# Reordered opening and attention stages of a fused transformer layer, with the last output sub-tile stored in two column halves

## The chip, the cores and the metric

The kernel runs on the 8 cores of one Trainium2 chip. Every core works on its own share of the 128 graphs, 16 graphs of 64 nodes, with its own copy of all weights; the cores exchange nothing. The metric is the device time of one execution in microseconds, that of the slowest core, as the median of the runs. TensorE multiplies and transposes, VectorE, ScalarE and GpSimd work on rows of 128 partitions, and SyncE only starts transfers. The engines run side by side and are ordered by semaphores that the kernel sets and awaits by hand.

## The reference

One pre-norm attention layer over 128 graphs of 64 nodes, hidden size 512, 8 heads of 64, with an adjacency mask per graph, and a GELU feed-forward part of 2048, all float32:

```python
def _layernorm(x, g, b, eps=1e-05):
    mu = jnp.mean(x, axis=-1, keepdims=True)
    var = jnp.var(x, axis=-1, keepdims=True)
    return (x - mu) * jax.lax.rsqrt(var + eps) * g + b
nx = _layernorm(x, ln1_g, ln1_b)
q = (nx @ Wq + bq).reshape(B, S, HEADS, HEAD_DIM)
k = (nx @ Wk + bk).reshape(B, S, HEADS, HEAD_DIM)
v = (nx @ Wv + bv).reshape(B, S, HEADS, HEAD_DIM)
scores = jnp.einsum('bqhd,bkhd->bhqk', q, k) / np.sqrt(HEAD_DIM)
scores = jnp.where(adj_mask[:, None, :, :], scores, NEG)
attn = jax.nn.softmax(scores, axis=-1)
out = jnp.einsum('bhqk,bkhd->bqhd', attn, v).reshape(B, S, H)
x = x + (out @ Wo + bo)
nx = _layernorm(x, ln2_g, ln2_b)
mlp = jax.nn.gelu(nx @ W1 + b1, approximate=False) @ W2 + b2
return x + mlp
```

## The kernel before

A core has 1024 tokens: 2 tiles of 512, each of 4 sub-tiles of 128 rows, so sub-tiles 0 to 7 (`SUBS` = 8). The first norm numbers them 0 to 7 and the second norm 8 to 15.

Every large product is made of three products in a rounded float32 form: each operand is cut into a high part (a rounding copy) and a low part (the original less the high part), and high x low, high x high and low x high are added up in PSUM (`three`, L843 to L847; `first_v`, L886, and the first `hidden`, L972, do the same in passes). So each weight chunk of 128 rows, each transposed sub-tile and each attention output needs a high part, made by ScalarE (`cut_hi`, L437; `hi_zT`, L459; `out_o`, L491), and a low part, made by GpSimd (`cut_lo`, L360) or VectorE (`cut_lo`, L671; `lo_zT`, L666; `lo_o`, L703). Which weight chunks VectorE cuts stands in `DVE_CHUNKS` (L250).

For one sub-tile of a norm the way is: statistics (`row_stats`, L634), variance (`mean_and_variance`, L642), the factor by GpSimd (`norm_power`, L355), `normalise` (L649), four transposes on TensorE (`turn`, L908), scaling by gain and shift on ScalarE (`full_zT`, L443; for sub-tile 0 on VectorE, L657), then `hi_zT` and `lo_zT`.

Each engine follows one hand-written list, and a step at the head of a list holds all behind it. TensorE's list (from L1024) is: warm-up products; transposes of sub-tiles 0 and 1; the v units of tile 0 (`first_v`), in which `turn_next_at` sets the product ahead of which the transposes of the next sub-tile stand; q and k units of tile 0 with the transposes of sub-tiles 4 to 7 between; the units of tile 1 mixed with the attention of sub-tiles 0 to 3 (`scores`, `transpose_probs`, `attend`, `project_out`) and the transposes of the second norm; the first hidden units with the attention of sub-tiles 4 to 7; and then the long stretch of hidden and down products to the end. The last down products are ordered so that three sub-tiles are complete first and the fourth last (L1093). `finish` (L734) adds the result to the rows, and SyncE stores each sub-tile (L341 to L344).

The transposes of sub-tiles 8 to 11 all go to one PSUM tensor, and each waits for the scaling of the one before (L913 to L915). VectorE's list in the attention stretch is the loop from L783; ScalarE's is the loop from L564.

## Time and profile before

| | us |
|---|---|
| median of 3 runs | 311.71 |
| lowest, highest run | 311.38, 311.81 |
| the profiled execution | 311.15 |
| its span, slowest core (core 1) | 309.4 |
| spans of its eight cores | 305.8 to 309.4 |

The profile is of one execution. A span runs from the first to the last instruction of a core; the execution's own time is 1.75 us more than the span of its slowest core. In a timeline each row has the start, the duration, the engine and line, the operation and its tiles, the number of instructions merged into it, and in brackets how long the engine had stood still before and for whom. The ends of TensorE's products are modelled, as they are pipelined; the distance of two starts is the better measure. The granted clock is 1.00 at TensorE's full 2.4 GHz and 0.50 at 1.2 GHz.

### The profile page before, as it was taken

What the parts mean: (1) busy time and instruction counts of PE and PEld (TensorE: products, weight loads), DVE (VectorE), ACT (ScalarE), POOL (GpSimd) and SP (SyncE); (2) the same over time, 40 slices, a digit from 0 to 9 for tenths busy, and PEclk for the clock granted to TensorE, in tenths of its full rate; (3) what the DMA queues carried; (4) which work ended last, traced back from release to release, by engine and by line L of the source; (5) the groups of instructions that cost most, each with busy time, mean ns of one, the idle gap of its engine ahead of it and who ended that gap; (6) DMA issues with size and microseconds to landing.
All of it is one profiled execution on the core that took longest, in us unless ns stands there. A gap on an engine that the chain in (4) does not pass through costs nothing.

```text
span 309.4 us, 5105 instructions; the slowest of 8 cores (305.8 to 309.4 us)
## 1 busy us (share of the span) xinstructions
PE 297.9 (96%) x1789; PEld 242.5 (78%) x1789; DVE 136.7 (44%) x232; ACT 114.6 (37%) x224; POOL 105.4 (34%) x93
## 2 busy tenths in 40 slices
PE   7899999999996999999999999999999999999995
PEld 6767887777784868777888888888888888888884
DVE  3847613567563547562785222554331211212123
ACT  2677379233464355553953112532101010010100
POOL 2626954970061006949599313700000000000000
PEclk9999999999999899999999999999999999999999
DMA  6999100013030053050470000000030000000003
GB/s 159 283 285 223 56 3 0 0 23 117 2 127 13 0 177 96 2 136 2 140 203 0 0 2 0 1 0 2 13 124 2 0 0 0 2 0 0 2 0 137
DMA packets 9737, 18.05 MB, mean 58 GB/s; under 512 B 1000, under 2 KB 1136, under 8 KB 9712
## 3 DMA queue, kind: packets, MB, share of 16 engines
q1 hardware_dynamic: 9696, 17.71, 19.6%
q8 instruction: 15, 0.25, 0.3%
q14 instruction: 10, 0.08, 0.1%
q10 hardware_dynamic: 16, 0.00, 0.0%
HBM read 15.62 MB, written 2.10 MB: 57 GB/s over the span
## 4 chain that ended last, share of the span: by engine, by line
PE 87%; ACT 6%; issue 2%; DVE 2%; DMA 1%; POOL 0%; ACTq 0%; DVEq 0%; POOLq 0%
PE ps_unit L845 17%; PE ps_unit L847 16%; PE ps_unit L846 16%; PE ps_o L845 5%; PE ps_o L847 5%; PE ps_o L846 5%; ACT zT_full L456 3%; PE ps_unit L904 3%; PE ps_pair L845 2%; PE ps_pair L847 2%; PE ps_pT L845 2%; PE ps_pT L847 2%; PE ps_pair L846 2%; PE ps_pT L846 2%; PE ps_unit L988 2%
## 5 line engine op out<-in xcount | busy, mean ns | idle before, releaser
L729 DVE CAST h_hi<-h 128x512 fp32r<-128x512 f32 x32 | 16.2, 505 | 92.7 <-PE ps_o L847 91.2
L364 POOL TENSOR_TENSOR w_lo<-w_raw,w_hi 128x512 fp32r<-128x512 f32 x32 | 43.9, 1392 | 38.9 <-ACT w_hi L441 38.8
L515 ACT ACTIVATE h<-ps_unit,cols_sb 128x512 f32<-128x512 f32 x24 | 16.5, 690 | 107.6 <-PE ps_unit L847 101.6
L845 PE MATMUL ps_unit<-yT_lo,w_hi 128*128 128x512 f32 x120 | 47.6, 397 | 0.0
L847 PE MATMUL ps_unit<-yT_hi,w_lo 128*128 128x512 f32 x120 | 46.8, 390 | 0.0
L846 PE MATMUL ps_unit<-yT_hi,w_hi 128*128 128x512 f32 x120 | 46.7, 389 | 0.0
L731 DVE TENSOR_TENSOR h_lo<-h,h_hi 128x512 fp32r<-128x512 f32 x32 | 26.7, 833 | 3.3
L847 PEld LDWEIGHTS ps_unit<-yT_hi,w_lo 128*128 128x128 f32 x120 | 22.5, 188 | 4.8
L845 PEld LDWEIGHTS ps_unit<-yT_lo,w_hi 128*128 128x128 f32 x120 | 22.5, 188 | 4.9
L846 PEld LDWEIGHTS ps_unit<-yT_hi,w_hi 128*128 128x128 f32 x120 | 22.5, 188 | 4.5
L845 PE MATMUL ps_o<-w_lo,h_hi 128*128 128x512 f32 x64 | 24.9, 389 | 0.0
L847 PE MATMUL ps_o<-w_hi,h_lo 128*128 128x512 f32 x64 | 24.9, 389 | 0.0
L846 PE MATMUL ps_o<-w_hi,h_hi 128*128 128x512 f32 x64 | 24.9, 389 | 0.0
L358 POOL TENSOR_TENSOR rstd<-var_eps,neg_half 128x1 f32<-128x1 f32 x16 | 10.2, 642 | 38.3 <-DVE var_eps L647 38.3
L441 ACT ACTIVATE w_hi<-w_raw 128x512 fp32r<-128x512 f32 x32 | 18.8, 625 | 0.0
L845 PE MATMUL ps_unit<-wo_lo,oT_hi 128*128 128x512 f32 x32 | 13.3, 414 | 2.4 <-DVE oT_lo L707 2.4
L847 PEld LDWEIGHTS ps_o<-w_hi,h_lo 128*128 128x128 f32 x64 | 12.0, 188 | 2.6
L845 PEld LDWEIGHTS ps_o<-w_lo,h_hi 128*128 128x128 f32 x64 | 12.0, 188 | 2.5
L846 PEld LDWEIGHTS ps_o<-w_hi,h_hi 128*128 128x128 f32 x64 | 12.0, 188 | 2.5
L456 ACT ACTIVATE yT_full<-ps_zT,cols_sb 128x128 f32<-128x128 f32 x24 | 9.1, 463 | 13.1 <-PE ps_zT L917 13.1
L845 PE MATMUL ps_unit<-zT_lo,wk_hi 128*128 128x512 f32 x32 | 13.2, 413 | 0.0
L640 DVE BATCH_NORM_STATS2 stats<-rows 128x6 f32<-128x512 f32 x16 | 11.0, 690 | 4.8 <-DMA rows<-x 4.0
(123 smaller groups left out, 596.3 us busy)
## 6 DMA issues: line engine op xcount, KB each, us to landing
w_raw<-W SPq DMA_DIRECT2D x16, 256.0 KB, 4.8
w_raw<-W SPq DMA_DIRECT2D x4, 1024.0 KB, 5.4
rows<-x SPq DMA_DIRECT2D x8, 256.0 KB, 10.3
out<-rows SPq DMA_DIRECT2D x8, 256.0 KB, 2.2
wv_raw<-Wv SPq DMA_DIRECT2D x4, 256.0 KB, 6.1
wq_raw<-Wq SPq DMA_DIRECT2D x4, 256.0 KB, 11.5
wk_raw<-Wk SPq DMA_DIRECT2D x4, 256.0 KB, 12.0
wo_raw<-Wo SPq DMA_DIRECT2D x1, 1024.0 KB, 15.4
```

The source lines that it names most:

```text
L358: pool.tensor_tensor(rstd[:, m, :], var_eps[:, m, :], neg_half[:, :], ALU.pow).then_inc(rstd_ready, 1)
L364: pool.tensor_tensor(lo, raw, hi.bitcast(FP32), ALU.subtract).then_inc(w_ready_pool, 1)
L441: act.activation(hi, raw, ACT.Copy).then_inc(w_hi_ready, 1)
L456: act.activation(full[:, c, :], turned(m)[:, c, :], ACT.Identity, bias=beta_col[:, c:c + 1], scale=g_col[:, c:c + 1]).then_inc(zT_full_rea ...
L515: act.activation(h[:, q % RING, :], ps_unit[BANK["hidden", q]][:, :], ACT.Gelu, bias=b1_col[:, q % FC:q % FC + 1])\
L640: dve.bn_stats(stats[:, m, :], rows[:, m % SUBS, :]).then_inc(stats_ready, 1)
L729: dve.tensor_copy(h_hi[:, q % 2, :], h[:, q % RING, :]).then_inc(h_hi_ready, 1)
L731: dve.tensor_tensor(h_lo[:, q % 2, :], h[:, q % RING, :], h_hi[:, q % 2, :].bitcast(FP32), ALU.subtract)\
L845: pe.matmul(ps, lhs_hi, rhs_lo, start=start, stop=False)
L846: pe.matmul(ps, lhs_hi, rhs_hi, start=False, stop=False)
L847: return pe.matmul(ps, lhs_lo, rhs_hi, start=False, stop=stop)
L904: ins = pe.matmul(ps_unit[t % 2][:, :], (zT_hi, zT_lo)[lhs][0][:, c, own], wv[rhs][:, c, :], start=k == 0, stop=k == len(products) - 1)
```

## The change

It moves steps in the lists of four engines and splits the last store; no arithmetic is added or dropped.

- Opening: VectorE normalises sub-tile 1 ahead of the scaling of sub-tile 0, takes the statistics of sub-tile 3 ahead of the normalisation of sub-tile 2, and cuts the last chunk of Wv behind that. GpSimd gives the factor of sub-tile 2 ahead of its third chunk. The second chunk of Wq goes from GpSimd to VectorE. ScalarE scales and rounds sub-tiles 2 and 3 ahead of the first chunk of Wq. TensorE transposes sub-tile 2 in v sub-tile 0 and sub-tile 3 in v sub-tile 1.
- Attention: the probability transposes of sub-tiles 2 and 3 stand ahead of the transposes of sub-tiles 8 and 9; ScalarE copies the former first; VectorE makes the low parts of attention output 3 ahead of those of sub-tile 9; the transposes of sub-tile 11 stand ahead of the last unit, not inside it.
- End: the last sub-tile is added in two halves of 256 columns, the first stored by SyncE and the second by ScalarE.

```diff
-        DVE_CHUNKS = (V_CHUNK + KC - 1, Q_CHUNK + KC - 1)
+        DVE_CHUNKS = (V_CHUNK + KC - 1, Q_CHUNK + 1, Q_CHUNK + KC - 1)
@@ SyncE
-            for n in range(SUBS):
+            for n in range(SUBS - 1):
                 sp.wait_ge(out_ready, n + 1)
                 sp.dma_start(out_v[n, :, :], rows[:, n, :]).then_inc(out_stored, 16)
+            sp.wait_ge(out_ready, SUBS)
+            sp.dma_start(out_v[SUBS - 1, :, 0:HALF], rows[:, SUBS - 1, 0:HALF]).then_inc(out_stored, 16)
@@ GpSimd
             norm_power(1)
             cut_lo(V_CHUNK)
             cut_lo(V_CHUNK + 1)
+            norm_power(2)
             cut_lo(V_CHUNK + 2)
-            norm_power(2)
             norm_power(3)
             cut_lo(Q_CHUNK)
-            cut_lo(Q_CHUNK + 1)
             cut_lo(Q_CHUNK + 2)
@@ ScalarE
             out_unit(0, 0)
-            cut_hi(Q_CHUNK)
             full_zT(2)
             hi_zT(2)
+            full_zT(3)
             out_unit(0, 1)
-            full_zT(3)
             hi_zT(3)
+            cut_hi(Q_CHUNK)
             cut_hi(Q_CHUNK + 1)
@@ ScalarE
             for n in range(1, SL - 1):
+                out_pT(n)
                 if n > 1:
                     full_zT(SUBS + n - 2)
-                out_pT(n)
-                if n > 1:
                     hi_zT(SUBS + n - 2)
@@ ScalarE, at its end
+            act.wait_ge(out_ready, SUBS + 1)
+            act.dma_start(out_v[SUBS - 1, :, HALF:DIM], rows[:, SUBS - 1, HALF:DIM]).then_inc(last_half_stored, 16)
+            act.wait_ge(last_half_stored, 16)
@@ VectorE
             normalise(0)
             mean_and_variance(1)
+            normalise(1)
             full_zT0()
-            normalise(1)
             lo_zT(0)
             row_stats(2)
             mean_and_variance(2)
+            row_stats(3)
+            normalise(2)
+            mean_and_variance(3)
             cut_lo(V_CHUNK + KC - 1)
-            normalise(2)
+            normalise(3)
             lo_zT(1)
-            row_stats(3)
-            mean_and_variance(3)
-            normalise(3)
             lo_zT(2)
...
             lo_zT(3)
+            cut_lo(Q_CHUNK + 1)
             cut_lo(Q_CHUNK + KC - 1)
@@ VectorE
                 normalise(SUBS + n)
-                if n:
-                    lo_zT(SUBS + n - 1)
+                if n == 1:
+                    lo_zT(SUBS)
                 lo_o(n + 1)
+                if n == 2:
+                    lo_zT(SUBS + 1)
@@ VectorE, at its end
-            for t in range(SL):
+            for t in range(SL - 1):
                 finish(SL + t)
+            dve.wait_ge(acc_done, SUBS)
+            dve.wait_ge(b2_added, SUBS)
+            for half in (slice(0, HALF), slice(HALF, DIM)):
+                dve.tensor_tensor(rows[:, SUBS - 1, half], ps_acc[SL - 1][:, half], rows[:, SUBS - 1, half],
+                                  ALU.add).then_inc(out_ready, 1)
@@ TensorE
-                        turn(t + 1)
+                        turn(t + 2)
@@ TensorE
-            for t, turn_next_at in enumerate((None, 4, 4, None)):
-                first_v(t, turn_next_at)
+            first_v(0, 10)
+            first_v(1, 8)
+            first_v(2)
+            first_v(3)
@@ TensorE
                 transpose_probs(n)
+                if n > 1:
+                    turn(SUBS + n - 2)
                 scores(n + 1)
...
                 project_out(n)
-                turn(SUBS + n - 1)
             transpose_probs(SL - 1)
+            turn(SUBS + SL - 3)
...
             unit(1, UNITS - 2)
-            unit(1, UNITS - 1, between=lambda: turn(SUBS + SL - 1), before_chunk=1)
+            turn(SUBS + SL - 1)
+            unit(1, UNITS - 1)
```

## Rows read from the trace of the kernel before

**Rows 1.** The page: TensorE's busy time, and the statistics among the groups.

```profile
PE 297.9 (96%) x1789; PEld 242.5 (78%) x1789; DVE 136.7 (44%) x232; ACT 114.6 (37%) x224; POOL 105.4 (34%) x93
...
L640 DVE BATCH_NORM_STATS2 stats<-rows 128x6 f32<-128x512 f32 x16 | 11.0, 690 | 4.8 <-DMA rows<-x 4.0
```

**Rows 2.** Span and mean granted clock of three cores.

```profile
core 1: 309.4 us, clock 0.994
...
core 4: 305.8 us, clock 0.998
core 5: 307.2 us, clock 1.000
```

**Rows 3.** Timeline of the opening, core 1: v products, ScalarE's scaling, first q product.

```profile
15.63 1.08 PE L904 MATMUL ps_unit<-wv_hi,zT_hi 128*128 128x512 f32 x4
...
17.25 1.51 ACT L456 ACTIVATE zT_full<-ps_zT,ln_cols 128x128 f32<-128x128 f32 x4 [0.19 <-PE ps_zT L917]
...
17.91 1.08 PE L904 MATMUL ps_unit<-wv_hi,zT_lo 128*128 128x512 f32 x4
...
19.62 1.17 PE L904 MATMUL ps_unit<-wv_hi,zT_hi 128*128 128x512 f32 x4 [0.64 <-ACT zT_hi L465]
...
26.55 0.39 PE L845 MATMUL ps_unit<-zT_lo,wq_hi 128*128 128x512 f32 x1
```

**Rows 4.** Timeline of TensorE near 96 us, core 1.

```profile
93.19 0.69 PE L957 MATMUL ps_o<-probsT,v 64*64 64x64 f32 x32 [0.34 <-ACT probsT L489]
...
95.76 0.39 PE L847 MATMUL ps_unit<-wv_hi,zT_lo 128*128 128x512 f32 x1
98.55 0.47 PE L845 MATMUL ps_unit<-wo_lo,oT_hi 128*128 128x512 f32 x1 [2.41 <-DVE oT_lo L707]
```

**Rows 5.** Timelines of ScalarE and VectorE in the same stretch, core 1.

```profile
94.00 0.66 ACT L495 ACTIVATE oT_hi<-ps_o 128x256 fp32r<-128x256 f32 x2 [1.15 <-PE ps_o L957]
...
94.29 0.55 DVE L654 TENSOR_SCALAR z<-rows,moments,rstd 128x512 f32<-128x512 f32 x1 [0.80 <-POOL rstd L358]
...
97.50 0.75 DVE L707 TENSOR_TENSOR oT_lo<-ps_o,oT_hi 128x256 fp32r<-128x256 f32 x2
```

**Rows 6.** One stretch on core 1, then core 4: busy, granted clock third from last.

```profile
100.00:102.00 2.00, 2.00 (x6) 1.53 (x5) 0.00 (x0) 0.00 (x0) 0.00 (x0) 0.50 0.03 8
...
100.00:102.00 2.00, 2.00 (x40) 1.62 (x39) 1.69 (x5) 1.65 (x5) 0.00 (x0) 1.00 0.00 0
```

**Rows 7.** Timeline of TensorE at the first hidden unit, core 1.

```profile
110.84 1.17 PE L988 MATMUL ps_unit<-yT_hi,w_hi 128*128 128x512 f32 x4 [0.50 <-ACT yT_hi L465]
```

**Rows 8.** Timelines of GpSimd and VectorE in the opening, core 1.

```profile
10.81 2.51 POOL L364 TENSOR_TENSOR wv_lo<-wv_raw,wv_hi 128x512 fp32r<-128x512 f32 x2 [0.97 <-ACT wv_hi L441]
...
12.05 1.82 DVE L674 TENSOR_TENSOR wv_lo<-wv_raw,wv_hi 128x512 fp32r<-128x512 f32 x1
...
17.49 1.44 DVE L654 TENSOR_SCALAR z<-rows,moments,rstd 128x512 f32<-128x512 f32 x1 [0.80 <-POOL rstd L358]
```

**Rows 9.** Issues from 4.3 to 4.74 us, core 1: x, KB, us to landing.

```profile
rows<-x SPq DMA_DIRECT2D x1, 256.0 KB, 7.3
```

**Rows 10.** Timelines of TensorE in the opening: core 4 twice, then core 5.

```profile
13.95 1.08 PE L904 MATMUL ps_unit<-wv_hi,zT_hi 128*128 128x512 f32 x4
...
24.82 0.39 PE L845 MATMUL ps_unit<-zT_lo,wq_hi 128*128 128x512 f32 x1
...
26.09 0.39 PE L845 MATMUL ps_unit<-zT_lo,wq_hi 128*128 128x512 f32 x1
```

**Rows 11.** Timeline, core 1: ScalarE's one DMA issue, and the last addition.

```profile
1.05 0.53 ACTq L519 DMA_DIRECT2D ln_rows<-ln  x1
...
306.09 0.69 DVE L738 TENSOR_TENSOR rows<-ps_o,rows 128x512 f32<-128x512 f32 x1 [0.67 <-PE ps_o L847]
```

**Rows 12.** Stores of the output, core 1: issue in ns, landing in us.

```profile
L343 SPq DMA_DIRECT2D out<-rows x8: 332/333/343, 223.2 to 306.9; - x8
...
DMA to landing us min/median/max: 2.1/2.2/3.5
```

4 lines of the change are left out of this document (3 added, 1 removed).

## The prediction

> **What bounds the kernel now.** TensorE is busy 96% of the span [rows 1], so only a stretch in which it stands still, or works at its lower clock, can be won; everything else on the chain of waits is TensorE's own products. I read the list of waits for those stretches, then the timeline around each. The spans of the eight cores differ [rows 2]: core 1 is the slowest at 309.4 us, core 4 has 305.8 and core 5 has 307.2, and the result is that of the slowest, so each saving has to be counted for several cores. Three kinds of loss are seen on core 1.
>
> First, the opening. Products of the first v sub-tiles follow one another at 0.23 us (the group of four at 17.91 ends at about 18.83), but the next sub-tile starts at 19.62, held by ScalarE's rounding of the transposed rows, and the one after starts as late again (two such waits); the q products begin at 26.55 [rows 3]. That is twice 0.79 us. Because the transpose stands only four products into the sub-tile before, ScalarE's 1.51 us of scaling and the rounding behind it do not fit under the eight products left.
>
> Second, the stretch near 96 us. The last product of the unit starts at 95.76 and the fourth output projection at 98.55, held 2.41 us by VectorE's low parts of the attention output [rows 4]. ScalarE had given the high parts from 94.00 on, VectorE was free of its normalisation at 94.84, yet it took the low parts only at 97.50: it stood at the low parts of a transposed sub-tile whose high parts came later [rows 5]. Behind the stall the granted clock of core 1 is 0.50, its lower level of 1.2 GHz, while that of core 4 stays at 1.00 [rows 6]. From the first q product to the end core 1 takes 309.4 - 26.55 = 282.85 us and core 4 takes 305.8 - 24.82 = 280.98 [rows 2, 3, 10]; the 1.9 us between them are the price of the dip.
>
> Third, 0.50 us before the first hidden product at 110.84, held by ScalarE's rounding of the last sub-tile [rows 7].
>
> **The change, part by part.** *Middle.* No instruction is added. Low parts of the output go ahead of the wait for the rounding. The fourth probability transposes go ahead of the transposes of sub-tile 9 (0.44 us), so ScalarE copies them as much earlier, and the wait of 0.34 us in front of the attention product at 93.19 goes [rows 4]. The high parts then begin near 93.66 instead of 94.00 and end at 94.32; VectorE's normalisation still ends at 94.84 [rows 5], and it is now the later of the two. The pair takes 0.75, so the low parts are there at about 95.55; before, 0.30 us passed from their end (98.25) to the product (98.55). The projection starts at 95.85 and TensorE is free for it at 95.99 - 0.34 = 95.65, so a stall of 0.2 remains. Gain 98.55 - 95.85 = 2.7 us, the 0.34 included. With only 0.2 us of standing still the clock has no cause to fall, as it did not on the waits of 0.8 us in the opening, behind which the products keep their 0.23 us: another 1.9 us on the cores that had the dip. The wait that VectorE now has in front of the low parts of sub-tile 9 delays nothing near: those are read by the hidden units after 110 us.
>
> The transpose of sub-tile 11 moves from behind three products to in front of the unit, so ScalarE can begin some 0.5 us earlier relative to TensorE (behind its copy of the unit before). That pays off the 0.50 us in [rows 7]. If that copy takes it back, 0.1 remains; I take 0.5. Middle together: 2.7 + 1.9 + 0.5 = 5.1 on a core with a dip, 2.4 to 2.7 + 0.5, about 3.0, on one without.
>
> *Opening.* Normalisation of sub-tile 1 goes ahead of the scaling of sub-tile 0 on VectorE, which costs that scaling about 0.2 us, and lets the transposes of sub-tile 1 follow the warm-up at once. Sub-tiles 2 and 3 are normalised earlier and their transposes sit two products before the end of v sub-tile 0 and four before the end of v sub-tile 1. What pays for this is the last low part of Wv, which VectorE cuts: before, it runs from 12.05 to 13.87, over 1 us of it standing against GpSimd's two cuts of 10.81 to 13.32 [rows 8]. Now the statistics of sub-tile 3 (0.69 [rows 1]), the small steps between (about 0.45) and the normalisation of sub-tile 2 (0.55) stand in front of it, and that normalisation meets GpSimd's third cut just as sub-tile 3's did in the profile, where it took 1.44 us [rows 8] instead of the 0.55 of [rows 5]. Counting on: statistics of 2 and 3 end at 12.9 (the load of 3 is there by 11.7 [rows 9]); GpSimd gives the factor of 2 at 12.96 and starts its third cut (1.26 us) to 14.2; sub-tile 2 is normalised at 14.5; the low part of Wv is there at 15.5. The last product of v sub-tile 0, which ran at 15.4, now runs at 15.65, so sub-tile 1 begins at 15.9 instead of 15.63 [rows 3], with the transpose of sub-tile 2 already behind it. From there TensorE is nearly always the later one: twelve products of 0.23 and the transpose of sub-tile 3 give 19.1 for v sub-tile 2, for which ScalarE's high parts come at 18.95; twelve more give 21.85 (high parts 21.65) and twelve more 24.6. The q products start at 24.6 instead of 26.55: 1.9 us.
>
> Is something late next? ScalarE's first cut of Wq moves from 16.4 to 21.6 and the others follow; GpSimd's and VectorE's cuts in turn, one moved to VectorE, each held by the other engine's: the last is ready at 25.85, and the fourth group of three products wants it at 24.6 + 9 x 0.23 = 26.65. A margin of 0.8 us: cost zero, and up to 0.5 if a cut is held once more. The cuts of Wk stay behind them in order, and their products come 11 us later.
>
> Core 4, whose array was warm earlier, began its second v sub-tile at 13.95 and its q products at 24.82 [rows 10]. The same count gives 15.5 and 24.25 there: only 0.6 us, since the late part of Wv takes back what the two stalls give. Core 5 stands at 26.09 [rows 10], 1.1 to 1.3 us behind core 4 with its inputs and all that follows; it goes to 25.35, a gain of 0.75.
>
> At this place the Trainium skill speaks against the change. Its page "SBUF — State Buffer", section "SBUF: two separate sides", says that VectorE and GpSimd share a pair of ports that is locked for the full instruction and that the loser waits; by it every cut handed to VectorE beside a running GpSimd cut costs the latter's length, about what [rows 8] show, and were it to hold for both VectorE steps in front of Wv's last part the q products would start some 0.5 us later than in my count.
>
> *Tail.* The last addition of 0.69 us at 306.09 [rows 11] becomes two of 256 columns, about 0.38 each by the pair of 0.75 in [rows 5] (also 128x256 from the accumulator). The second half is therefore ready at 306.85, 0.07 later than before, and goes out by ScalarE's queue, whose only issue in the trace takes 0.53 us [rows 11] against SyncE's 0.33; stores, all of one size, land in 2.2 us at the median [rows 12]. No row shows one of half that size. If all of the 2.2 us were data, half the size would save 1.1; if none were, nothing; the later start and the slower issue cost 0.07 to 0.27. So -1.0 to +0.3. I take 0: a least landing of 2.1 against a median of 2.2, for stores alone and for stores that follow one another, looks like a delay and not like data.
>
> The Trainium skill's page "DMA: Bandwidth & Descriptors" (section "Anatomy of one DMA — SWDGE (gpsimd) path") has a fit of 2.0 us plus bytes over 436 GB/s for GpSimd's path, by which half the bytes would save an estimated 0.30 us, and its section "Issuing engines are not separate DMA queues" says a second issuing engine saves only issue time. By these the tail would gain about 0.2; the trace of before has no row for it.
>
> **The sum.** Core 1: 309.4 - 5.1 - 1.9 = 302.4. Core 4: 305.8 - 3.0 - 0.6 = 302.2. Core 5: 307.2 - 3.0 - 0.75 = 303.45, the slowest. So the slowest core goes from 309.4 to 303.5, 5.9 us. The profiled execution took 311.15, 1.75 more than its span, and comes to 305.25; the median of the runs, 311.71, is 0.56 above it, and comes to 305.8.
>
> **The rivals.** *Opening gives nothing (0.18).* TensorE now stands twice inside v sub-tile 0, near 13.3 to 14.6 (transpose of sub-tile 2) and again before the last product, about 1.4 us together. After the same stall the clock fell on core 1 and not on core 4 [rows 4, 6]; if it falls here on one core, the dip of 1.9 us is paid in the opening, less some 0.4 for which TensorE would wait anyway: 305.8 + 1.5 = 307.3. For it speaks that any of eight cores is enough; against it, that the work before and after is dense.
>
> *The clock still falls, or the projection still waits (0.09).* If the low parts are held by another step, or the clock dips elsewhere in the attention stretch, 1.9 to 2.7 us of the middle are not won: 305.8 + 2.7 = 308.5.
>
> *GpSimd does not stand in VectorE's way (0.05).* If VectorE wins both races in the opening, Wv's last part is ready 0.9 us earlier, and with 0.3 from the tail: 304.6.
>
> *The order change hides nothing on the slowest core (0.03).* The saved time is then waited for at the next semaphore (Wq's cuts, input of another sub-tile): 311.7.
>
> *Slower (0.04).* One mechanism: VectorE waits for the load of sub-tile 3 ahead of sub-tile 2 and of Wv's last part. All of layer one stands behind it in order. This load lands 7.3 us after an issue near 4.4 [rows 9], at 11.7, just ahead of the 12.2 at which its statistics could start. Each microsecond of landing beyond 12.2 costs one; it decides from 12.2 + 5.9 = 18.1 us on, and at 19, a load twice as slow as this one, the result is 305.8 + 6.8 = 312.6.
>
> The forecast has 0.61, from 305.0 to 306.9 with the tail's 0.3 and 0.5 for a held cut. The range goes down to 304.4 and up to 308.2, with the first rival and the lower one inside (0.84); the other three, 0.16, stay out. About 0.2% (0.6 us) can be told from no change: faster 0.61 + 0.18 + 0.09 + 0.05 = 0.93, same 0.03, slower 0.04.
>
> **What the profile would show.** Right: the gap in front of the fourth output projection under 0.4 us and the granted clock 1.00 through 100 us on all cores; no wait before the first hidden product; v sub-tiles 2 and 3 start without waiting for ScalarE; q products at 24.2 to 25.4; a wait of TensorE in v sub-tile 0 for VectorE or GpSimd. Wrong: the q products begin later than 26 on some core, a clock below 1.00 before 20 us or behind 96, a wait at the cuts of Wq, or a last store that lands over 3 us after the last addition.

## The result, and the profile after

| | before | after |
|---|---|---|
| median, us | 311.54 (4 runs) | 307.33 (4 runs) |
| lowest, highest | 310.76, 311.81 | 307.09, 308.69 |
| the profiled execution | 311.15 | 308.69 |
| its slowest core | core 1, 309.4 | core 5, 307.1 |

The ratio of the two is 0.9868, with a 95% interval of 0.983 to 0.9907: 4.2 us faster. The forecast was 305.8, so 1.5 us less was won than forecast. The record also has a fifth execution of the changed kernel, 306.14 us, outside these four; with it the median would be 307.11. In some executions one half of the chip runs at a lower clock throughout and the time is 5 to 13% longer; all medians here leave those out. The page of the changed kernel, three of its lines (span, TensorE's busy share, granted clock in 40 slices):

```profile
span 307.1 us, 5109 instructions; the slowest of 8 cores (303.1 to 307.1 us)
...
PE 297.5 (97%) x1789; PEld 242.0 (79%) x1789; DVE 137.8 (45%) x234; ACT 114.1 (37%) x224; POOL 104.4 (34%) x92
...
PEclk9979999999999999999999999999999999999998
```

Beside [rows 1] the busy time hardly differs, as no arithmetic was taken out. What is new is in the clock line: on this core the only low slice inside the work is in the opening, near 19 us (the very last one is the end of the span). The spans and mean clocks of the cores, which answer to [rows 2]:

```profile
core 1: 305.4 us, clock 0.986
...
core 4: 304.2 us, clock 1.000
core 5: 307.1 us, clock 0.991
core 6: 303.1 us, clock 1.000
```

Core 6 stands where the forecast put the middle of the field; core 5, which sets the time, is 4.0 us behind it.

**The attention stretch.** TensorE on core 6, which answers to [rows 4] and [rows 7]: the attention product, the last product of the unit, the first product of the fourth output projection, the last product before the hidden units, and the first of these.

```profile
90.59 0.69 PE L970 MATMUL ps_o<-probsT,v 64*64 64x64 f32 x32
...
93.16 0.39 PE L860 MATMUL ps_unit<-wv_hi,zT_lo 128*128 128x512 f32 x1
93.56 0.47 PE L858 MATMUL ps_unit<-wo_lo,oT_hi 128*128 128x512 f32 x1
...
103.40 0.39 PE L860 MATMUL ps_unit<-wv_hi,zT_lo 128*128 128x512 f32 x1
103.66 0.70 PE L1001 MATMUL ps_unit<-yT_hi,w_hi 128*128 128x512 f32 x2
```

The waits in front of the attention product and of the first hidden product are gone, and of the 2.41 us in front of the projection 0.17 are left: it starts 0.40 us after the product ahead of it, where the usual distance is 0.23. From the attention product to the projection it is 93.56 - 90.59 = 2.97 us, against 98.55 - 93.19 = 5.36 in [rows 4]; from there to the first hidden product 10.10, against 12.29 in [rows 4, 7]. VectorE's low parts stand directly before the projection and no longer behind the rounding of a sub-tile, and the stretch from 90 to 110 us has one clock on all eight cores, of which two stand here (the clock is third from last, as in [rows 6]):

```profile
92.89 0.41 DVE L712 TENSOR_TENSOR oT_lo<-ps_o,oT_hi 128x256 fp32r<-128x256 f32 x1
```

```profile
core 1: us, PE busy (x) PEld busy (x) DVE busy (x) ACT busy (x) POOL busy (x), PEclk, DMA share, GB/s
90.00:110.00 20.00, 19.98 (x183) 15.64 (x182) 10.61 (x21) 10.97 (x25) 4.29 (x5) 1.00 0.22 73
...
core 5: us, PE busy (x) PEld busy (x) DVE busy (x) ACT busy (x) POOL busy (x), PEclk, DMA share, GB/s
90.00:110.00 20.00, 19.98 (x152) 15.76 (x152) 11.75 (x22) 11.33 (x25) 5.87 (x6) 1.00 0.17 54
```

In the trace of before the same window has 0.91 on five of the eight cores, core 1 among them. The whole work between the opening and the end says the same: from the first q product to the last product of the kernel it is 277.2 us on the three cores of before that keep their clock and 278.8 to 279.0 on the five that do not, and 273.8 to 274.0 on all eight cores after. So the new middle is worth 3.3 us on a core without the dip and 5.0 on one with it.

**The opening.** The q products start at 24.42 us on core 6 but at 26.66 on core 1, where [rows 3] have 26.55, and at 28.28 on core 5, where [rows 10] have 26.09. From 12 to 24 us the granted clock is 0.80, 0.86, 0.86, 0.86 and 0.79 on cores 1, 2, 3, 5 and 7 and 1.00 on the others. Core 5 in its timeline (ScalarE's first rounding of Wv; VectorE's normalisation of sub-tile 2; TensorE's transposes of that sub-tile, v products, first q product):

```profile
10.51 0.63 ACT L444 ACTIVATE wv_hi<-wv_raw 128x512 fp32r<-128x512 f32 x1 [5.20 <-DMA wv_raw<-Wv]
...
15.19 1.41 DVE L659 TENSOR_SCALAR z<-rows,moments,rstd 128x512 f32<-128x512 f32 x1 [0.15 <-POOL rstd L362]
...
16.88 0.63 PE L930 MATMUL ps_zT<-ident,z 128*128 128x128 f32 x4 [1.68 <-DVE z L659]
...
18.08 1.91 PE L917 MATMUL ps_unit<-wv_hi,zT_hi 128*128 128x512 f32 x4
...
28.28 0.39 PE L858 MATMUL ps_unit<-zT_lo,wq_hi 128*128 128x512 f32 x1
```

ScalarE waited 5.20 us for its first chunk of Wv to land and rounded it 3.1 us later than on core 6 (7.41), and behind a wait of 1.68 us four v products take 1.91 us instead of 1.08. The window from 18 to 20 us has the clock at 0.50:

```profile
18.00:20.00 2.00, 2.00 (x6) 1.54 (x6) 1.14 (x2) 1.62 (x5) 0.00 (x1) 0.50 1.00 319
```

**The end.** From the start of the last product to the end of the span it takes 4.63 to 5.15 us on the eight cores, before 3.64 to 4.04. The half that SyncE stores lands in 1.7 to 1.9 us, the half that ScalarE stores in 2.7 to 3.1.

So three things are to be explained: whether the middle is all of the gain, what the opening's new order did, and why the second half lands late.

### The profile page after: what moved, and what is told of

It is laid out like the page before. It is cut to its first block, busy times and chain, and to the rows that moved or that the text cites. A ratio compares the mean times of both kernels' runs of the same rounds, so it can differ in the third digit from the quotient of the medians.

```text
span 307.1 us, 5109 instructions; the slowest of 8 cores (303.1 to 307.1 us)
## 1 busy us (share of the span) xinstructions
PE 297.5 (97%) x1789; PEld 242.0 (79%) x1789; DVE 137.8 (45%) x234; ACT 114.1 (37%) x224; POOL 104.4 (34%) x92
## 4 chain that ended last, share of the span: by engine, by line
PE 89%; ACT 3%; DMA 3%; issue 2%; DVE 1%; SPq 0%; POOL 0%; DVEq 0%; ACTq 0%; POOLq 0%
PE ps_unit L858 17%; PE ps_unit L860 16%; PE ps_unit L859 16%; PE ps_o L858 5%; PE ps_o L860 5%; PE ps_o L859 5%; PE ps_unit L917 3%; DMA wv_raw<-Wv 3%; PE ps_pT L858 2%; PE ps_pair L858 2%; PE ps_pair L860 2%; PE ps_pair L859 2%; PE ps_pT L860 2%; PE ps_pT L859 2%; ACT zT_full L459 2%; PE ps_unit L1001 2%
## 5 line engine op out<-in xcount | busy, mean ns | idle before, releaser
L736 DVE TENSOR_TENSOR h_lo<-h,h_hi 128x512 fp32r<-128x512 f32 x32 | 25.9, 811 | 3.3
L674 DVE TENSOR_TENSOR zT_lo<-zT_full,zT_hi 128x512 fp32r<-128x512 f32 x8 | 6.2, 773 | 18.5 <-ACT zT_hi L468 18.5
L858 PE MATMUL ps_unit<-zT_lo,wq_hi 128*128 128x512 f32 x32 | 12.8, 400 | 0.2 <-ACT v L476 0.2
```

The source lines that it names most:

```text
L674: dve.tensor_tensor(lo, full, hi.bitcast(FP32), ALU.subtract).then_inc(zT_ready, 1)
L736: dve.tensor_tensor(h_lo[:, q % 2, :], h[:, q % RING, :], h_hi[:, q % 2, :].bitcast(FP32), ALU.subtract)\
L858: pe.matmul(ps, lhs_hi, rhs_lo, start=start, stop=False)
```

## The experiments

### Each part of the change by itself

The attention part alone, on the kernel before:

```diff
+                if n > 1:
+                    turn(SUBS + n - 2)
                 scores(n + 1)
...
-                turn(SUBS + n - 1)
             transpose_probs(SL - 1)
+            turn(SUBS + SL - 3)
...
-            unit(1, UNITS - 1, between=lambda: turn(SUBS + SL - 1), before_chunk=1)
+            turn(SUBS + SL - 1)
+            unit(1, UNITS - 1)
```

and ScalarE's and VectorE's lists of the change in that stretch.

> The kernel before with only the attention part of the change (probability transposes first, low parts of output 3 first, transposes of sub-tile 11 ahead of the unit). Theory: the trace of after shows the stall of 2.4 us, the waits of 0.34 and 0.50 us and the lower clock near 100 us gone on every core, so on the slowest core 3.4 us and mostly the dip of 1.9 us are won: 306.0 to 308.0, about 4.5 us under before, no lower clock near 100 us on any core. Rival (the gain of the change comes from its opening and the middle only shifts the wait): less than 1.5 us, over 310.

Measured: 306.52 us against 311.35, ratio 0.9845 (0.9829 to 0.9862), so -4.8 us. Gains against the kernel before are counted by this ratio, as that kernel was timed anew beside each group of runs. The clock from 90 to 110 us is 1.00 on all cores.

The opening part alone (`DVE_CHUNKS` and the four lists up to the first q unit):

```diff
+            first_v(0, 10)
+            first_v(1, 8)
+            first_v(2)
+            first_v(3)
```

> The kernel before with only the opening part of the change. Theory: the two waits of 0.8 us for ScalarE go, but the last low part of Wv comes later and the clock falls or stays low on some core, so the q products of the slowest core start at 26 to 27 us as before: the time is within 1 us of before, 310.5 to 312.5, with a lower granted clock between 10 and 21 us on one core or more. Rival (the opening does what I forecast, 1 to 2 us): 309.5 to 310.5 and q products of all cores under 25.5 us.

Measured: 311.07 us, ratio 0.9983 (0.9974 to 0.9992), so -0.5 us. The q products start between 24.78 and 27.02 us on its cores, against 24.82 to 26.71 before: the average core is 0.2 us later, not 0.6 to 1.9 earlier. Five cores are late, at 25.67 to 27.02: in three of them VectorE's normalisation of sub-tile 1 takes 1.40 us instead of 0.55, in three the granted clock from 12 to 24 us is 0.86 (one core has both). The other three stand at 24.78 to 25.17. The two latest, cores 0 (26.95) and 7 (27.02), are among those with the lower clock and had no slow normalisation of sub-tile 1. There TensorE waits 1.71 and 1.89 us for sub-tile 2, and on core 0 four products behind that wait take up to 1.91 us instead of 1.07. Core 0, TensorE behind the wait, and its clock from 18 to 20 us (third from last):

```profile
15.54 0.63 PE L917 MATMUL ps_zT<-ident,z 128*128 128x128 f32 x4 [1.71 <-DVE z L653]
...
18.00:20.00 2.00, 2.00 (x6) 1.49 (x5) 0.21 (x1) 1.59 (x4) 0.00 (x0) 0.50 0.95 271
```

The split end alone (VectorE's part; the two stores are those of the change):

```diff
+            for half in (slice(0, HALF), slice(HALF, DIM)):
+                dve.tensor_tensor(rows[:, SUBS - 1, half], ps_acc[SL - 1][:, half], rows[:, SUBS - 1, half],
+                                  ALU.add).then_inc(out_ready, 1)
```

> The kernel before with only the last sub-tile in two halves, the second stored by ScalarE's queue. Theory: the store that ScalarE issues lands 2.8 to 3.0 us after its issue in the trace of after, against 1.7 to 1.9 for SyncE's half, so the way from the last product to the end grows by about 1.0 us: 312.2 to 313.2. Rival (the longer tail belongs to that one execution): within 0.4 us of before.

Measured: 312.04 us, ratio 1.0026 (1.0016 to 1.0036): +0.8 us. ScalarE's half lands in 2.8 to 3.9 us.

The change with the old end (VectorE's part; one store by SyncE again):

```diff
-            for t in range(SL - 1):
+            for t in range(SL):
                 finish(SL + t)
```

> The changed kernel with its end as before (one addition, one store by SyncE). Theory of the slow store: 1.0 us less than the changed kernel, 306.0 to 306.8. Rival: the same as the changed kernel, 307.3 within 0.4.

Measured: 306.55 us, ratio 0.9845 (0.9832 to 0.9858). That is the time of the attention part alone. So the middle is the whole gain, and the opening adds nothing on top that could be told from noise. The end costs 307.33 - 306.55 = 0.8 us. The intervals of these two kernels (0.983 to 0.9907 and 0.9832 to 0.9858) overlap, but the split end by itself costs the same, clear of noise, and the traces show the time at the end of every core: from the last product to the end it takes 4.9 us on average over the cores with the change's end and 4.1 with the old one.

One part of that 4.1 belongs to neither. In the kernel before and with the attention part alone it is 3.9 and 3.8. The four kernels in which GpSimd's list is one cut shorter and nothing was put in its place (the change, the opening alone, the old end, and the longer warm-up below) have 0.37 to 0.40 us between GpSimd's last two semaphore steps, with which the program closes and which the timelines leave out, on every core; all the others have 0.08 or 0.09. So taking a cut of Wq out of GpSimd's list comes with 0.3 us more at the very end of the kernel, and as much of what the opening may give is lost there. What makes these steps slow stays open.

### The opening: who stands in VectorE's way

In this last kernel the eight cores fall in two groups. Sub-tile 1 is normalised in 0.55 us on cores 1, 2, 4 and 6, and in 1.40 on cores 0, 3, 5 and 7. The timeline of core 0 (GpSimd's factor and first cut of Wv, the normalisation, then TensorE: transposes of sub-tile 1, v products, first q product):

```profile
8.18 0.55 POOL L358 TENSOR_TENSOR rstd<-var_eps,neg_half 128x1 f32<-128x1 f32 x1 [1.15 <-DVE var_eps L645]
...
8.69 1.26 POOL L364 TENSOR_TENSOR wv_lo<-wv_raw,wv_hi 128x512 fp32r<-128x512 f32 x1
8.84 1.40 DVE L652 TENSOR_SCALAR z<-rows,moments,rstd 128x512 f32<-128x512 f32 x1 [0.80 <-POOL rstd L358]
...
10.38 0.63 PE L918 MATMUL ps_pT<-ident,z 128*128 128x128 f32 x4 [1.25 <-DVE z L652]
...
12.49 2.22 PE L905 MATMUL ps_unit<-wv_hi,zT_hi 128*128 128x512 f32 x4 [1.03 <-ACT zT_hi L464]
...
14.51 1.91 PE L905 MATMUL ps_unit<-wv_hi,zT_lo 128*128 128x512 f32 x4
...
26.55 0.39 PE L846 MATMUL ps_unit<-zT_lo,wq_hi 128*128 128x512 f32 x1
```

GpSimd gives the factor of sub-tile 1 and, if the first chunk of Wv is rounded by then, goes straight on to its cut. It starts 0.15 us ahead of VectorE, and the normalisation takes 0.85 us longer. VectorE scales sub-tile 0 only behind it, so everything moves. The four cores with 1.40 start their q products at 26.55, 26.41, 26.40 and 25.85, a mean of 26.30; the four with 0.55 at 25.43, 24.36, 25.08 and 24.98, a mean of 24.96. The same four slow ones have a clock of 0.81 to 0.87 between 12 and 24 us, the others 1.00.

These 1.34 us between the groups are not all the collision's. The slow cores also got their rows of x later: they normalise sub-tile 0 at 7.14, 6.98, 7.01 and 6.45 us, the others at 6.61, 5.81, 6.02 and 5.91, which is 0.8 us on average. Core 0, then core 2:

```profile
7.14 0.55 DVE L652 TENSOR_SCALAR z<-rows,moments,rstd 128x512 f32<-128x512 f32 x1 [0.16 <-POOL rstd L358]
...
5.81 0.55 DVE L652 TENSOR_SCALAR z<-rows,moments,rstd 128x512 f32<-128x512 f32 x1 [0.16 <-POOL rstd L358]
```

Counted from that normalisation, the first q product comes after 19.39 to 19.43 us on the four cores with the collision and after 18.55 to 19.07 on the others. A core whose rows come late finds Wv's first chunk already rounded, so it is the late cores that collide (the chunk is rounded by 7.04 us on core 0 and by 8.02 on core 2, and sub-tile 1 is normalised from 8.84 and from 7.51); and the collision adds 0.3 to 0.9 us to a delay they have anyway.

The page "SBUF — State Buffer" of the Trainium skill, section "SBUF: two separate sides", says that a GpSimd instruction and a VectorE instruction in a two-port mode, or with two inputs in SBUF, share a pair of ports, which belongs to whichever starts first for its whole instruction. The rows agree in kind: a head start of 0.15 us of GpSimd costs VectorE 0.85. Of the cut's 1.26 us 1.11 were left when VectorE started, so the loss is smaller than the full rest of the cut.

The cure is to hold GpSimd until the normalisation is done, at both places where a cut follows a factor:

```diff
             norm_power(1)
+            pool.wait_ge(z_ready, 2)
             cut_lo(V_CHUNK)
             cut_lo(V_CHUNK + 1)
             norm_power(2)
+            pool.wait_ge(z_ready, 3)
             cut_lo(V_CHUNK + 2)
```

> The changed kernel with its old end (as e4, 306.55 us), and GpSimd waits for z of sub-tile 1 before its first cut of Wv and for z of sub-tile 2 before its third. Theory: in after VectorE's normalisation of sub-tile 1 takes 1.41 us instead of 0.55 on the cores whose Wv was there early, and that of sub-tile 2 takes 1.42 on all, because a cut of GpSimd has started just before; with the waits both take 0.55, the transposes of sub-tile 1 follow those of 0 by 1.7 us on all cores, and the q products start 0.8 to 1.6 us earlier (24 to 25.3 us): 305.0 to 306.0. Rival: the later cuts of Wv hold TensorE as long, q products at 25 to 27, 306.5 within 0.4.

Measured, on the change with the old end: 305.31 us, ratio 0.981 (0.9793 to 0.9826), 1.2 us less than without the waits. Of these 0.3 are GpSimd's last two steps, which lie 0.08 us apart again (from the last product to the end it is 3.9 us instead of 4.1), and have nothing to do with the collisions. All normalisations take 0.55, the clock from 12 to 24 us is 1.00 on all cores, and the q products start at 24.66 to 25.83. The second wait only moves its collision on. Core 0 (VectorE's cut of Wv's last chunk, TensorE's wait for GpSimd's third):

```profile
13.93 1.26 POOL L364 TENSOR_TENSOR wv_lo<-wv_raw,wv_hi 128x512 fp32r<-128x512 f32 x1 [0.86 <-DVE z L654]
...
14.02 1.72 DVE L674 TENSOR_TENSOR wv_lo<-wv_raw,wv_hi 128x512 fp32r<-128x512 f32 x1
...
15.34 1.02 PE L907 MATMUL ps_unit<-wv_lo,zT_hi 128*128 128x512 f32 x2 [0.70 <-POOL wv_lo L364]
```

So the first wait alone was tried, in the same kernel:

```diff
             norm_power(1)
+            pool.wait_ge(z_ready, 2)
             cut_lo(V_CHUNK)
```

> The change with the old end, and of GpSimd's two waits only the first: no first cut of Wv before sub-tile 1 is normalised. In the run with no wait, the four cores whose normalisation of sub-tile 1 took 1.40 us are the four whose granted clock fell below 1.00 between 12 and 24 us, and their q products start at 25.85 to 26.55, against 24.36 to 25.43 on the other four. Theory, the first collision is what makes a core slow: with the first wait alone no core's clock falls there, q products start at 24.4 to 25.6, and the time is 305.3 to 305.7, near the 305.3 with both waits; the normalisation of sub-tile 2 still takes 1.42. Rival, the second collision and the wait of TensorE for sub-tile 2 behind it make the clock fall: some cores are still below 1.00 in 12 to 24 us, q products near 26 on them, and the time is 306.3 to 306.6 as without a wait.

Measured: 304.99 us, ratio 0.9805 (0.9786 to 0.9824), the fastest median of all runs, a little under the 305.3 to 305.7 expected. Core 4:

```profile
7.97 0.55 DVE L653 TENSOR_SCALAR z<-rows,moments,rstd 128x512 f32<-128x512 f32 x1 [0.80 <-POOL rstd L358]
...
8.72 1.27 POOL L364 TENSOR_TENSOR wv_lo<-wv_raw,wv_hi 128x512 fp32r<-128x512 f32 x1 [0.86 <-DVE z L653]
...
13.40 1.42 DVE L653 TENSOR_SCALAR z<-rows,moments,rstd 128x512 f32<-128x512 f32 x1 [0.16 <-POOL rstd L358]
...
15.10 0.63 PE L919 MATMUL ps_zT<-ident,z 128*128 128x128 f32 x4 [1.02 <-DVE z L653]
```

The second collision is there on every core (1.41 to 1.43 us), and TensorE stands still 1.02 us for it here (up to 1.61, on core 1). Yet the clock is 1.00 from 12 to 24 us on all eight, and the q products start at 24.70 to 25.36, 18.51 to 19.24 us behind the normalisation of sub-tile 0. Here the latest rows of x were normalised at 6.72 us, 0.4 earlier than without the wait, so the profiles alone would flatter it; the medians are 1.2 (by the ratios) to 1.6 us apart. The first collision, 0.3 to 0.9 us on the late cores, and the 0.3 at the very end make up most of that. Removing the second collision too, the only one the prediction had counted, gives nothing more that the runs can show (305.31 and 304.99 have intervals that overlap).

More warm-up products before the v products, in the change with the old end:

```diff
-WARM_UP = (9, 3, 2)
+WARM_UP = (9, 3, 6)
```

> As e4 (306.55 us), with 6 warm-up products instead of 2 between the transposes of sub-tile 1 and the first v product, in the 1.0 us in which TensorE stands there. Theory: the lower clock between 12 and 21 us that four or five cores show comes from TensorE standing before and inside v sub-tile 0; with the gap filled fewer cores fall, the slowest core's q products move from 26.5 to about 25.8: 305.6 to 306.3. Rival (the clock falls for the later stalls, or the input of the slowest core is late anyway): 306.5 within 0.3, as many cores with the lower clock.

Measured: 306.36 us, ratio 0.9833 (0.982 to 0.9846), 0.2 us less than without, inside the intervals, and so nearer to the rival (306.5) than to the theory. In its profile the clock falls on one core only (0.96), but the five cores with the first collision still start their q products at 25.60 to 26.46 and the other three at 24.44 to 24.52. Here too the five had their rows later (sub-tile 0 normalised at 6.18 to 7.07 us, the others at 5.90 to 5.93). Counted from there, the first q product comes after 19.39 to 19.42 us on the five and after 18.53 to 18.62 on the three: the collision costs 0.8 us at full clock. The four cores with the collision and a clock of 0.81 to 0.87 in the kernel without the longer warm-up have the same 19.39 to 19.43, so there the lower clock behind the first collision cost nothing: TensorE has to wait for sub-tile 2 at either clock.

ScalarE rounds the chunks of Wv one after the other behind the high part of sub-tile 0, so the first four v products take 1.92 us (core 1 of the combined kernel below). Taking the second chunk ahead of it, in the kernel with both waits, the longer warm-up and a better end (below):

```diff
             cut_hi(V_CHUNK)
+            cut_hi(V_CHUNK + 1)
             hi_zT(0)
-            for c in range(1, KC):
+            for c in range(2, KC):
```

> As e10, with ScalarE rounding the second chunk of Wv ahead of sub-tile 0, in the 2.2 us in which it stands. Theory: the first four v products, which take 1.9 us because the chunks are rounded 0.55 us apart, take 1.4, and GpSimd's second cut, the factor of sub-tile 2 and all behind come 0.6 to 1 us earlier; q products 0.5 to 0.9 us earlier on every core: 304.0 to 304.6. Rival (the chunk lands late and holds sub-tile 0 instead): 305 to 306.

Measured: 306.65 us, ratio 0.9844 (0.983 to 0.9857), 1.6 us more than the same kernel without this edit (305.06). This was a miss. Core 1 in its timeline:

```profile
8.81 2.50 POOL L368 TENSOR_TENSOR wv_lo<-wv_raw,wv_hi 128x512 fp32r<-128x512 f32 x2 [0.86 <-DVE z L664]
...
10.71 1.15 DVE L679 TENSOR_TENSOR zT_lo<-zT_full,zT_hi 128x512 fp32r<-128x512 f32 x1 [0.83 <-ACT zT_hi L470]
...
10.87 1.41 PE L922 MATMUL ps_unit<-wv_hi,zT_hi 128*128 128x512 f32 x4
...
14.61 0.63 PE L935 MATMUL ps_zT<-ident,z 128*128 128x128 f32 x4 [0.95 <-DVE z L664]
...
15.97 1.20 PE L922 MATMUL ps_unit<-wv_lo,zT_hi 128*128 128x512 f32 x2 [0.74 <-POOL wv_lo L368]
...
16.98 1.91 PE L922 MATMUL ps_unit<-wv_hi,zT_hi 128*128 128x512 f32 x4
```

The first four products do take 1.41 us. But GpSimd now goes on to its second cut at once, VectorE's low part of sub-tile 0 meets it (1.15 instead of 0.69), and TensorE, having finished earlier, waits longer, twice in a row. Behind the two waits the clock falls, here and on four other cores (0.86 from 12 to 24 us), and the q products start at 27.06 on this core.

### The end: why the second half lands late

Both halves stored by SyncE, on the kernel with the attention part alone (306.52), with VectorE's two additions of the change:

```diff
-            sp.wait_ge(out_stored, 16 * SUBS)
+            sp.wait_ge(out_ready, SUBS)
+            sp.dma_start(out_v[SUBS - 1, :, 0:HALF], rows[:, SUBS - 1, 0:HALF]).then_inc(out_stored, 16)
+            sp.wait_ge(out_ready, SUBS + 1)
+            sp.dma_start(out_v[SUBS - 1, :, HALF:DIM], rows[:, SUBS - 1, HALF:DIM]).then_inc(out_stored, 16)
+            sp.wait_ge(out_stored, 16 * (SUBS + 1))
```

> As e1 (306.52 us), with the last sub-tile in two halves, both stored by SyncE. Theory: it is ScalarE's queue and not the split that costs; SyncE's half landed 1.7 to 1.9 us after its issue against 2.1 for a whole store, so this is 0 to 0.3 us under e1, 306.2 to 306.5. Rival (the split itself costs, two stores wait for each other): 307.2.

Measured: 307.10 us, ratio 0.9864 (0.9851 to 0.9877). The theory of a slow queue missed by 0.6 us: the end takes 4.1 to 5.0 us from the last product, although ScalarE stores nothing. So ScalarE's queue is not what is slow.

The change's end on the same kernel, with ScalarE also storing the whole of sub-tile 6, so that its last store is not its first:

```diff
+            act.wait_ge(out_ready, SUBS - 1)
+            act.dma_start(out_v[SUBS - 2, :, :], rows[:, SUBS - 2, :]).then_inc(last_half_stored, 16)
             act.wait_ge(out_ready, SUBS + 1)
             act.dma_start(out_v[SUBS - 1, :, HALF:DIM], rows[:, SUBS - 1, HALF:DIM]).then_inc(last_half_stored, 16)
```

> As e1, with the last sub-tile in two halves, the second by ScalarE, and the whole sub-tile before it stored by ScalarE too. Theory A (every store by ScalarE's queue lands late): both land 2.8 us or more after their issue, time 307.2. Theory B (only the first store of a queue that has been idle for 300 us is late): the first lands after 2.9, the second after about 1.9, time 306.4 to 306.7.

Measured: 306.13 us, ratio 0.9822 (0.9803 to 0.984). ScalarE's whole store lands in 2.2 us and its half in 1.8, and the end takes 3.47 to 3.54 us. That could mean that a queue's first store is slow, but then SyncE's halves above should have been quick. The views of the DMA engines in the last microseconds show another cause. The line of GB/s has 40 slices of about 0.1 us. First the kernel before, core 1, from 305.5 us:

```profile
GB/s 399 315 399 399 399 378 357 357 336 357 399 399 399 378 357 294 105 0 0 0 0 0 210 336 378 378 357 441 378 126 84 0 84 0 0 0 0 0 0 0
...
q14 instruction: 1, 0.01, 1.0%
```

Then the changed kernel, core 5, from 303 us, with its issues (KB each, us to landing):

```profile
GB/s 360 340 380 440 360 400 280 120 0 0 100 290 330 340 290 330 350 290 120 40 0 80 0 0 10 30 10 10 10 10 0 0 0 0 0 0 0 0 0 0
...
q14 instruction: 1, 0.01, 0.5%
...
out<-rows SPq DMA_DIRECT2D x1, 128.0 KB, 1.7
out<-rows ACTq DMA_DIRECT2D x1, 128.0 KB, 2.9
```

And both halves by SyncE, core 5, from 302 us:

```profile
GB/s 389 389 266 103 0 0 82 307 348 328 185 62 0 82 20 246 307 338 236 72 10 0 0 0 0 0 0 10 20 20 31 0 0 0 0 0 0 0 0 0
...
q14 instruction: 1, 0.01, 2.3%
```

Each has one transfer of queue 14, kind "instruction", 8 KB: the lone slice of 84, 80 or 82. In the kernel before it comes after the data of the last store, and nothing is behind it. In the two others it comes while data of the halves are still to go, and a thin trail of 10 to 30 GB/s follows 0.3 to 1.4 us later. By the packets of the changed kernel's core 5, 135 of the 144 of ScalarE's store are done 0.17 us before this transfer begins; it lasts 0.31 us, and the nine left start as it ends, run one behind the other and take 0.51. Nine is a sixteenth of 144, so they are presumably the share of the one DMA engine that carried this transfer; the trace doesn't name engines. In the kernel with both halves on SyncE it lasts 1.47 us, and again nine packets start as it ends.

If that is the cause, the change's own end must be quick once this transfer lies elsewhere. On the kernel with the attention part alone and the change's end, SyncE's list was made eight instructions longer, with waits that had long been met, ahead of its last weight loads:

```diff
-            sp.wait_ge(o_done, SUBS)
+            for _ in range(9):
+                sp.wait_ge(o_done, SUBS)
```

> As e1 (306.52 us) with the change's own end (second half stored by ScalarE), and eight more waits that are already fulfilled in SyncE's list, ahead of its last weight loads. Theory: the late landing is not a matter of the queue or of the split; in the traces of after, e3 and e7 an instruction load of 8 KB falls into the last store, and the nine packets of the store on that one DMA engine start only when it is over, while in before, e1 and e8 it comes behind the store's data. Its time moved with the length of SyncE's list (e7 longest: earliest, e8 shortest: latest). With eight more instructions it comes before the last stores, ScalarE's half lands in 1.8 to 1.9 us, the way from the last product's start to the end is 3.5 instead of 4.6 to 5.0, and the time is 306.1 to 306.5. Rival (the half is late because ScalarE's queue was idle): still 2.7 to 3.1 us, 307.2.

Measured: 305.88 us, ratio 0.9824 (0.9808 to 0.984). No transfer of queue 14 is left in the last microseconds (it comes 80 us earlier), there is no trail, and ScalarE's half lands in 1.8 to 1.9 us, on core 1 from 302 us:

```profile
GB/s 410 369 369 389 410 185 62 0 20 215 317 348 297 277 369 358 287 113 21 0 0 0 0 0 0 0 0 0 0 0 0 0 0 0 0 0 0 0 0 0
...
q1 hardware_dynamic: 271, 0.35, 24.0%
q10 hardware_dynamic: 144, 0.13, 9.4%
...
out<-rows SPq DMA_DIRECT2D x1, 128.0 KB, 1.7
out<-rows ACTq DMA_DIRECT2D x1, 128.0 KB, 1.8
```

From the last product to the end it takes 3.47 to 3.66 us, against 4.63 to 5.15 with the change's end and 3.63 to 3.94 with the old one on this kernel. So the late landing is this transfer's doing, and it belongs to SyncE's list, with whose length it moved. With it gone the split end is worth about 0.3 us by these profiles; the medians, 306.52 and 305.88, are further apart, but their intervals overlap. The Trainium skill's page "DMA: Bandwidth & Descriptors", section "Issuing engines are not separate DMA queues", says that all issuers share the same 16 engines and that a second one saves only issue time. The traces agree: 1.7 to 1.9 us for a half on either queue in this kernel.

### Together

Both waits, the longer warm-up and the end of the kernel in which ScalarE stores twice:

```diff
+            pool.wait_ge(z_ready, 2)
             cut_lo(V_CHUNK)
...
+            pool.wait_ge(z_ready, 3)
             cut_lo(V_CHUNK + 2)
...
+            act.wait_ge(out_ready, SUBS - 1)
+            act.dma_start(out_v[SUBS - 2, :, :], rows[:, SUBS - 2, :]).then_inc(last_half_stored, 16)
```

> All that helped: the changed kernel with GpSimd's two waits (e5), 6 warm-up products (e6) and the end of e8. Theory: e5's 305.31, less 0.3 to 0.4 for the end and 0 to 0.2 for fewer cores with the lower clock: 304.7 to 305.1. Rival (the slowest core is set by its input, so warm-up adds nothing, and the end of e8 was luck): 305.3 within 0.3.

Measured: 305.06 us, ratio 0.9793 (0.978 to 0.9806), all spans between 302.1 and 303.4. Against both waits with the old end (0.981) the gain lies within the intervals, and the time fits both the theory and its rival. The kernel with the first wait alone and the old end (304.99) is as fast, and simpler. Its opening with the better end wasn't tried.

The openings side by side, from the profiled execution of each kernel; the end is the mean time from the start of the last product to the end of the span, and the last column counts the cores, over all executions of the median, whose mean clock over the span is below 0.9965 (the middle costs none any more in these kernels):

| kernel | first q product, mean | latest core | end | median, us | cores with a low clock |
|---|---|---|---|---|---|
| before | 25.69 | 26.71 | 3.9 | 311.54 | |
| attention part alone | 25.39 | 26.89 | 3.8 | 306.52 | 10 of 32 |
| change, old end | 25.63 | 26.55 | 4.1 | 306.55 | 12 of 32 |
| ... longer warm-up | 25.39 | 26.46 | 4.2 | 306.36 | 3 of 40 |
| ... both waits | 25.04 | 25.83 | 3.9 | 305.31 | 2 of 32 |
| ... first wait alone | 25.01 | 25.36 | 3.8 | 304.99 | 2 of 32 |
| combined | 25.18 | 26.02 | 3.6 | 305.06 | 0 of 40 |

The first column and the second move with the landing of x and Wv in the one execution that was profiled, as well as with the order of steps.

## Why the prediction was right or wrong

**Middle: right.** Its steps are in the rows. The gap in front of the projection was to be 0.2 us and is 0.17; the attention product waits for nothing; the hidden products follow at once; the clock stays at 1.00. From [rows 4, 7] and the rows above, a core with the dip gains 5.36 - 2.97 = 2.39, then 12.29 - 10.10 = 2.19, and the 0.34 in front of the attention product: 4.9 us, where 5.1 was forecast. Over the whole stretch from the first q product to the last product it is 5.0 on a core with the dip and 3.3, where about 3.0 was forecast, on one without; so the dip itself is 1.7 us rather than 1.9. The part by itself gave 4.8 on the slowest core.

**Opening: wrong.** Forecast were 1.9 us on core 1, 0.6 on core 4 and 0.75 on core 5, the slowest; the change with the old end has the time of the attention part alone, so the term is 0 instead of 0.75, give or take the 0.5 us of the intervals. The step that failed is the sentence that normalising sub-tile 1 first "costs that scaling about 0.2 us, and lets the transposes of sub-tile 1 follow the warm-up at once". The prediction saw the race between VectorE and GpSimd for sub-tile 2 and for Wv's last part, and priced it. It did not see that the same race now stood at sub-tile 1. Before, the scaling of sub-tile 0 lay between the factor and that normalisation, and VectorE came to it when GpSimd's first cut was over or nearly over (with the attention part alone it takes 0.53 to 0.83 us on seven cores and 1.37 on one); the change removed that distance. The 1.40 us, with the scaling of sub-tile 0 queued behind, cost 0.85 instead of 0.2 and hit the cores whose rows come late, and it is the slowest of eight that counts. That is as much as core 5's whole 0.75. A second loss was put at nothing: 0.3 us at the very end for the cut taken out of GpSimd's list. Where neither the collision nor a lower clock behind the wait for sub-tile 2 happened, the count was good: 24.36 to 25.43 on four cores with the old end and 24.70 to 25.36 on all eight with the first wait, where 24.2 to 25.4 was forecast. With that wait the opening is worth 306.52 - 304.99 = 1.5 us (1.2 by the ratios).

**The first rival** gave 307.3, and 307.33 was measured, but that the two agree is in good part luck. Its mechanism, a clock that falls behind the wait for sub-tile 2, is real. It is what happened on core 5, the slowest of the changed kernel in the profile: behind 1.68 us of waiting two groups of four products take 1.91 and 1.83 us instead of 1.08, and from the first v product to the first q product it takes 28.28 - 11.91 = 16.37 us, against 24.42 - 10.40 = 14.02 on core 6. Of these 2.35 us 0.78 are the longer wait, and about 1.6 the clock, near the rival's 1.5. It happened too on cores 0 and 7 with the opening alone. But it is not what makes the opening worth nothing: with the old end no core of the profiled execution lost time so, and the time is 306.55, 0.7 above the forecast and not 1.5. The other 0.8 us are the end's, which the rival did not have. The fall does not follow from the wait's length alone: behind 1.61 us on core 1 of the kernel with the first wait the clock stays at 1.00. Why the clock falls early on cores with the first collision, and mostly did not with the longer warm-up, was not settled either.

**End: mis-sized.** The term was taken as 0, with +0.3 as its upper bound; it measured +0.8, by itself and, by the medians, within the change. The terms that were written down were sound: two additions take 0.76, ScalarE's issue 0.38 (not the 0.53 taken from [rows 11]), half a sub-tile lands in 1.7 to 1.9 instead of 2.0 to 2.2. That is about 0.3 us for the bytes, which agrees with the estimate of 0.30 that the prediction worked out from the Trainium skill's page "DMA: Bandwidth & Descriptors" (section "Anatomy of one DMA — SWDGE (gpsimd) path"), though that fit is for GpSimd's path and these stores are SyncE's and ScalarE's. What was missing is the instruction transfer, whose row stands in the DMA view of the kernel before, right behind the last store's data. The prediction looked at landings alone. That landing was named as a sign of being wrong if over 3 us, and it is 2.7 to 3.1.

**The sum.** 305.8 + 0.75 (opening) + 0.8 (end) = 307.35, against 307.33; with terms known to some 0.5 us each, so close a fit is chance. Slowest was to be core 5 with a span of 303.5, and in the profiled execution, of 308.69, it was core 5, with 307.1. That was luck: in the other three, of 307.09 to 307.55, the slowest spans are 305.5 to 306.0, on cores 5, 1 and 7. In the profiled one core 5's first chunk of Wv was rounded 3.1 us behind core 6's. Why weights land late on one core or another stays open, as does why the clock is low in ten of 32 cases with the old opening too.

**The other rivals.** The clock never fell behind 96 us, and the projection waited only 0.17 us. VectorE lost the race for sub-tile 2 wherever GpSimd was free to run it, so the fourth (304.6) did not come; where a wait decided both races for VectorE, Wv's last part took 1.72 us and the result was 305.31. The load of sub-tile 3 held VectorE on one core of the changed kernel, core 6, for 0.24 us, so the slower case did not come either.

## What to carry to other kernels

When a step is moved forward on one engine, look at what now starts beside it on the engine that gives it its input: here GpSimd's factor releases VectorE and GpSimd's own next cut in the same moment, and one wait on GpSimd was worth more (1.2 to 1.6 us, 0.3 of it at the very end) than the whole reordering it belongs to (0). On a kernel whose slowest core counts, a race that the late cores lose costs its full price. Before a difference between cores is put down to such a race, count from when each core had its input: here that took 1.3 us down to 0.3 to 0.9. Before a last store is split, read the DMA view of its last microseconds for transfers of other queues, and time the part alone.

## What the runs showed of the hardware that was not expected

- A transfer of the instruction queue, 8 KB, on the engines that carry the data, delays a last store by about 1 us (2.9 against 1.8 us for the same half). Where it falls depends on the length of SyncE's list: eight more instructions moved it by 80 us.
- Stalls of like size did not have the same effect on the clock: on core 1 of the kernel with the first wait alone it stays at 1.00 behind 1.61 us, on core 5 of the change it falls behind 1.68, and on core 1 of the kernel with the second chunk ahead behind 0.95 and 0.74 in a row.
- A lower clock did not always cost time: with the collision at sub-tile 1, the first q product comes 19.4 us after the normalisation of sub-tile 0 at a clock of 0.81 to 0.87 and at 1.00 alike.
- With one cut fewer in GpSimd's list its last two semaphore steps lie 0.37 to 0.40 us apart instead of 0.08, on every core of four kernels, and with one or two waits added to that list it is 0.08 or 0.09 again.
- With a head start of 0.15 us, GpSimd's cut turned a normalisation of 0.55 us into one of 1.40 (cores 0, 3, 5 and 7 of the change with the old end), and the same one, of sub-tile 2, near 13.4 us on all cores of the kernel with one wait.
